# Node stage of a graph layer: one joint K and Q bank, features split between ScalarE and VectorE, 64-row table products, other stores

## What was changed

K and Q of a tile go into one PSUM bank, of which there are two. ScalarE reads it twice (exponential, positive part), and VectorE makes both features in one instruction from SBUF. The copy of the transpose moves from VectorE to ScalarE. The tables' weights are no longer put into a block-diagonal 128x128 tile: each 64-row half of a transposed tile is multiplied by itself, into one of two PSUM banks, and ScalarE copies them out in two instructions. SyncE stores both tables with one transfer and stores a transpose ahead of its tile; the zeros behind the last edge go out as 13 larger blocks, one in each of the first 13 tiles, so that each tile has one register-addressed block instead of two.

```diff
+k.ysctab = dram(k, "ysctab", [2, NPAD, D], F32)     # ytab, sctab are its halves
-pK, pV, pQ, pY, pKV, pR = ...                       # one bank each
+pKQ, pV, pKV = [bank("pKQ0"), bank("pKQ1")], bank("pV"), bank("pKV")
+pY = ...[P, 2, 512];  pR = pY[:, 1, :]
 # SyncE, tile(n, j, turn, ahead)
-    wait(sp, xt_ready, n)
-    sp.dma_start(xtab[n], xt[:, j])
-    wait(sp, q_feat, n)
+    if ahead >= 1:
+        store_x(n + 1, 1 - j)
+    wait(sp, kq_feat, n)
     sp.dma_start(qtab[n], qf[:, j, :])
     wait(sp, y_copied, n)
-    sp.dma_start(k.ytab[rows, :], ysc[:, j, 0, :])
-    sp.dma_start(k.sctab[rows, :], ysc[:, j, 1, :])
-    fill(n, 0)
-    fill(n, 1)
+    sp.dma_start(k.ysctab[:, rows, :].rearrange("a p d -> p a d"), ysc[:, j])
+    fill(n)                     # two registers, one block of 128 rows
+for n in range(WITH):           # 14; past_bins holds 13 blocks
+    if n < len(past_bins):
+        sp.dma_start(chunks[past_bins[n]], zer[:, :].unsqueeze(1).to_broadcast([P, CH, RW]))
+    tile(n, n % 2, n // 2, 2)
 # VectorE, tile
-    low = min(pK, 0);  keep(n + 1);  qlow = min(pQ, 0)
-    kf = max(pK, 0) + exps;  qf = max(pQ, 0) + qexps
+    nc.vector.scalar_tensor_tensor(out=kqf[:, j, :], in0=exps[:, j, :], scalar=1.0, in1=above[:, j, :],
+                                   op0=ALU.min, op1=ALU.add)
     ...                         # the scan and the predicated copy stay
 # ScalarE, tile
     norm(n + 2, j)
-    exps = exp(low);  qexps = exp(qlow)
+    keep(n + 1, 1 - j, turn_after(j, turn))
+    wait(act, prod_kq, n)
+    nc.scalar.activation(exps[:, j, :], pKQ[j][:, :], ACT.Exp)
+    nc.scalar.activation(above[:, j, :], pKQ[j][:, :], ACT.Relu)
     vf = copy(pV)
-    ysc = copy(pY)              # 128x512
+    for h in range(2):          # 128x256 each
+        ysc[h] = copy(pY[:, h, 0:D])
 # TensorE, tile
-    pe.wait_ge(k_feat.sem, k_feat.of(n - 1))
+    pe.wait_ge(kq_exp.sem, kq_exp.of(n - 2))
     K -> pKQ[j][:, 0:D]
-    pe.wait_ge(q_feat.sem, q_feat.of(n - 1))
     Q -> pKQ[j][:, D:2 * D]
     ...                         # add_kv(n - 1) and V as before
     for ch in range(2):
-        matmul(pY[:, ch * D:(ch + 1) * D], xt[:, j, ch, :], wg[:, ch, :, :])
+        for h in range(2):
+            half = slice(h * MUL, (h + 1) * MUL)
+            matmul(pY[:, h, ch * P:(ch + 1) * P], xt[half, j, ch, :], wg[half, ch, :, :])
```

More of the change, by code:

```diff
@@ L78, in program @@
         k.deg = ctx.enter_context(nc.sbuf_tensor("deg", [P, NT], F32))
-        k.ytab = dram(k, "ytab", [NPAD, D], F32)
-        k.sctab = dram(k, "sctab", [NPAD, D], F32)
+        k.ysctab = dram(k, "ysctab", [2, NPAD, D], F32)
+        k.ytab, k.sctab = (k.ysctab[m:m + 1].rearrange("a n d -> (a n) d") for m in range(2))
         k.xtab = dram(k, "xtab", [NT, P, D], F32)
@@ L254, in stage_nodes @@
         wq, wk, wv = sb("wq", [P, 2, D]), sb("wk", [P, 2, D]), sb("wv", [P, 2, D])
[L255 to L258, removed]
+        wg = sb("wg", [P, 2, 2, MUL])
+        exps, above, kqf = sb("exps", [P, 2, 2 * D]), sb("above", [P, 2, 2 * D]), sb("kqf", [P, 2, 2 * D])
+        kf, qf, vf = kqf[:, :, 0:D], kqf[:, :, D:2 * D], sb("vf", [P, 2, 2, P + 1])
         ysc = sb("ysc", [P, 2, 2, D])
@@ L272, in stage_nodes @@
         tile_f, past, bin_of, bin_n = sb("tile_f", [P, 8]), sb("past", [P, 8, NT]), sb("bin_of", [P, 8]), sb("bin_n", [P, 4, 8], I32)
-        count_f = sb("count_f", [P, NT + 1])
         petab, acttab = sb("petab", [P, 2, 8], I32), sb("acttab", [P, 2, 8], I32)
-        ends, ends_i, fill_at = sb("ends", [P, NT + 1, 2]), sb("ends_i", [P, NT + 1, 2], I32), sb("fill_at", [P, NT + 1, 4], I32)
+        ends, ends_i, fill_at = sb("ends", [P, NT]), sb("ends_i", [P, NT], I32), sb("fill_at", [P, NT, 2], I32)
         pT = [bank("pT0"), bank("pT1")]
-        pK, pV, pQ, pY, pKV, pR = bank("pK"), bank("pV"), bank("pQ"), bank("pY"), bank("pKV"), bank("pR")
+        pKQ, pV, pKV = [bank("pKQ0"), bank("pKQ1")], bank("pV"), bank("pKV")
+        pY = c.enter_context(nc.psum_tensor("n_pY", [P, 2, 512], F32))
+        pR = pY[:, 1, :]
         XT = 7
@@ L292, in stage_nodes @@
         xt_ready = Signal(sem("xt_ready"), lead=LEAD)
-        prod_k = Signal(sem("prod_k"), lead=LEAD)
+        prod_kq = Signal(sem("prod_kq"), lead=LEAD)
         prod_v = Signal(sem("prod_v"), lead=LEAD)
-        prod_q = Signal(sem("prod_q"), lead=LEAD)
         prod_y = Signal(sem("prod_y"), lead=LEAD)
-        k_low, k_exp, k_feat = (Signal(sem(s), lead=LEAD) for s in ("k_low", "k_exp", "k_feat"))
-        q_low, q_exp, q_feat = (Signal(sem(s), lead=LEAD) for s in ("q_low", "q_exp", "q_feat"))
+        kq_exp, kq_feat = (Signal(sem(s), lead=LEAD) for s in ("kq_exp", "kq_feat"))
         v_copied = Signal(sem("v_copied"), lead=LEAD)
@@ L303, in stage_nodes @@
         xt_stored = [Signal(sem(f"xt_stored{j}"), 16, lead=1) for j in range(2)]
-        stored = [Signal(sem(f"stored{j}"), 48, lead=1) for j in range(2)]
+        q_stored = [Signal(sem(f"q_stored{j}"), 16, lead=1) for j in range(2)]
+        stored = [Signal(sem(f"stored{j}"), 16, lead=1) for j in range(2)]
         masked, ln_ready = sem("masked"), sem("ln_ready")
@@ L326, in edge_parts @@
             yield to[P - 1:P, 0:ELAST * w], flat[(P - 1) * GP * w:k.E * w].rearrange("(p g) -> p g", p=1)
+        past_bins = range(-(-k.E // P) // CH, TILES // CH)
+        WITH = len(past_bins) + len(past_bins) % 2
+        assert WITH <= NT - 3
         with nc.Block() as block:
@@ L335, in _, with store_x @@
                 sp.dma_start(acc[0:LAST, NT - 1, :], t["x"][(NT - 1) * P:N]).then_inc(x_in[-1], 16)
-                def tile(n, j, turn, ahead):
+                def store_x(n, j):
                     wait(sp, xt_ready, n)
@@ L341, in tile, with fill @@
                                  xt[:, j, :, :].rearrange("p a b -> p (a b)")).then_inc(xt_stored[j].sem, 16)
-                    wait(sp, q_feat, n)
-                    sp.dma_start(k.qtab[bass.ds(n, 1), :, :].rearrange("a p d -> p (a d)"), qf[:, j, :]).then_inc(stored[j].sem, 16)
+                def tile(n, j, turn, ahead):
+                    if ahead >= 1:
+                        store_x(n + 1, 1 - j)
+                    wait(sp, kq_feat, n)
+                    sp.dma_start(k.qtab[bass.ds(n, 1), :, :].rearrange("a p d -> p (a d)"), qf[:, j, :]).then_inc(q_stored[j].sem, 16)
                     wait(sp, y_copied, n)
                     rows = bass.ds(n * P, P)
-                    sp.dma_start(k.ytab[rows, :], ysc[:, j, 0, :]).then_inc(stored[j].sem, 16)
-                    sp.dma_start(k.sctab[rows, :], ysc[:, j, 1, :]).then_inc(stored[j].sem, 16)
-                    fill(n, 0)
-                    fill(n, 1)
-                def fill(n, which):
+                    sp.dma_start(k.ysctab[:, rows, :].rearrange("a p d -> p a d"), ysc[:, j]).then_inc(stored[j].sem, 16)
+                    fill(n)
+                def fill(n):
                     at = []
@@ L355, in fill @@
                         at.append(nc.values_load_multi_w_load_instructions(
-                            fill_at[0:1, bass.ds(n, 1), which + 2 * h:which + 2 * h + 1].rearrange("a b c -> a (b c)"),
+                            fill_at[0:1, bass.ds(n, 1), h:h + 1].rearrange("a b c -> a (b c)"),
                             engines=[mybir.EngineType.SP], min_val=0, max_val=most,
@@ L359, in fill @@
                     sp.dma_start(spots[bass.ds(at[0], P), bass.ds(at[1], RW)], zer[:, :]).then_inc(filled, 16)
-                for x in stored + xt_stored:
+                for x in stored + q_stored + xt_stored:
                     x.credit(sp)
                 spots = k.rec.rearrange("(n q) w -> n (q w)", q=CH)
+                chunks = k.rec.rearrange("(c p q) w -> c p q w", p=P, q=CH)
                 sp.wait_ge(tabs_ready, 1)
@@ L366, in _ @@
                 sp.wait_ge(memsets, 2)
-                fill(NT, 1)
-                tiles(sp, tile)
-                for x in (stored, xt_stored):
+                store_x(0, 0)
+                for n in range(WITH):
+                    if n < len(past_bins):
+                        sp.dma_start(chunks[past_bins[n]], zer[:, :].unsqueeze(1).to_broadcast([P, CH, RW])).then_inc(filled, 16)
+                    tile(n, n % 2, n // 2, 2)
+                with sp.Fori(0, (NT - 3 - WITH) // 2) as i:
+                    for j in range(2):
+                        tile(i * 2 + (j + WITH), j, i + WITH // 2, 2)
+                for n in range(NT - 3, NT):
+                    tile(n, n % 2, n // 2, NT - 1 - n)
+                for x in (stored, q_stored, xt_stored):
                     wait(sp, x[0], NT // 2)
@@ L373, in _ @@
                 sp.wait_ge(tabs_out, 32)
-                sp.wait_ge(filled, 16 * (2 * NT + 1))
+                sp.wait_ge(filled, 16 * (NT + len(past_bins)))
             @block.gpsimd
@@ L417, in _ @@
             def _(dve):
-                for s in (xt_ready, k_low, k_feat, q_low, q_feat, picked):
+                for s in (kq_feat, picked):
```

(66 more changed lines are left out.)

## The computation

```python
xn = layernorm(x)                              # every node
# linear attention, summed over all nodes
K = elu(xn @ Wk) + 1                           # = min(exp(k), 1) + max(k, 0)
Q = elu(xn @ Wq) + 1                           # kept per node
KV, Ksum = K.T @ (xn @ Wv), K.sum(0)           # per head
# node tables of the graph convolution
ys, yv   = xs @ w1_s / 8,  xv @ w1_v / 8       # gathered later by edge
scs, scv = xs @ wsc_s / 8, xv @ wsc_v / 8      # added later by node
# edges sorted by src: a place for each edge in the table of records
```

## Baseline

| what | value |
| --- | --- |
| median of 3 runs (lowest to highest) | 3299.11 us (3293.15 to 3300.22) |
| profiled execution: its own time, its span | 3287.93 us, 3286.2 us |
| busy over the span: PE, DVE, ACT, POOL | 85%, 70%, 56%, 61% |
| tables copied, first and last start (49 tiles) | 84.7 us, 331.5 us |
| mean of one: scan L496, predicated copy L500 (DVE) | 1842 ns, 1049 ns |
| mean of one: 128x256 from PSUM, L480, L485, L488, L493, L474 (DVE) | 413 to 424 ns |
| mean of one: 128x384 add of two SBUF tiles, L1131 to L1139 of the later sums (DVE) | 552 to 559 ns |
| mean of one: 128x512 table copy L611, 128x256 copy L608, norm L592 and L593 (ACT) | 601, 355, 439, 646 ns |
| SyncE's DMA issues, mean of one: table stores L346, L347 | 333, 402 ns |

### Its profile

One profiled execution on the slowest core, in us unless ns is written; L12 is line 12 of the kernel. 1 busy time (PEld: TensorE's weight loads), 2 busy tenths in 40 slices (PEclk: granted clock), 3 DMA queues, 4 the chain that ended last, 5 costly groups with the idle time before them and its releaser, 6 DMA issues. The chain is left out here.

```text
span 3286.2 us, 59426 instructions
## 1 busy us (share of the span) xinstructions
PE 2788.8 (85%) x11626; PEld 1638.4 (50%) x11627; DVE 2295.5 (70%) x7709; ACT 1826.4 (56%) x4317; POOL 1990.0 (61%) x1957
## 2 busy tenths in 40 slices
PE   0888699999999999788988888888887954999997
PEld 0777465565556555433333333333332854566564
DVE  3888677777777777488988988888886864223222
ACT  6444455555555555477777777777775232322222
POOL 4344477777777777577777777777774225233232
PEclk9999899989999999899999999999999755999998
DMA  7444233333333333365666666666667142222210
GB/s 188 147 152 154 99 129 124 126 127 125 127 127 127 126 125 127 120 190 192 198 194 200 199 197 192 199 202 197 192 196 140 59 152 92 63 62 74 94 62 9
DMA packets 239409, 460.33 MB, mean 140 GB/s; under 512 B 54390, under 2 KB 153994, under 8 KB 239096
## 3 DMA queue, kind: packets, MB, share of 16 engines
q0 software_dynamic: 88240, 239.90, 22.6%
q1 hardware_dynamic: 149510, 218.82, 20.9%
q10 hardware_dynamic: 1600, 0.92, 0.1%
HBM read 291.03 MB, written 175.17 MB: 142 GB/s over the span
## 5 line engine op out<-in xcount | busy, mean ns | idle before, releaser
L1047 POOL DMA_INDIRECT s_y<-ytab,s_w x832 | 871.3, 1047 | 266.2 <-issue 236.9
L1170 PE MATMUL s_pO<-s_msg,s_eq 128*128 128x512 f32 x1664 | 907.8, 628 | 144.3 <-DVE s_msg L1141 110.7
L783 POOL DMA_INDIRECT rec<-e_rec,e_place x784 | 759.8, 969 | 265.1 <-issue 205.9
L1092 ACT COPY sums<-s_pO x832 | 481.8, 579 | 283.1 <-PE s_pO L1170 267.6
L1170 PEld LDWEIGHTS s_pO<-s_msg,s_eq 128*128 128x128 f32 x1664 | 296.2, 194 | 547.4 <-issue 533.2
L1131 DVE TENSOR_TENSOR s_ev<-s_y,s_w 128x384 f32<-128x384 f32 x416 | 229.6, 552 | 153.0 <-DMA s_y<-ytab,s_w 136.0
L1166 PE MATMUL s_pO<-s_zero_b 128*128 128x512 bf16 x832 | 321.9, 387 | 0.0
L948 PE MATMUL e_pW<-e_fc,e_h 64*128 64x256 f32 x1568 | 297.6, 459 | 2.7 <-DVE e_rec L877 2.7
L1073 ACT ACTIVATE s_eq<-iota,s_w 128x128 f32<-128x128 f32 x832 | 288.1, 396 | 9.8 <-DMA s_w<-rec 9.8
L876 DVE TENSOR_SCALAR e_rec<-e_pW,e_shb 128x128 f32<-128x128 f32 x392 | 136.1, 347 | 220.2 <-PE e_pW L948 219.2
L2089 PE MATMUL x_pH<-x_xT,x_w 128*128 128x489 f32 (+1 forms) x512 | 221.5, 592 | 19.3 <-ACT x_hid L1993 18.4
(11 more groups left out here) (309 smaller groups left out, 5016.2 us busy)
## 6 DMA issues: line engine op xcount, KB each, us to landing
s_w<-rec SPq DMA_DIRECT2D x208, 528.0 KB
s_y<-ytab,s_w POOLq DMA_INDIRECT x832
rec<-n_zer SPq DMA_DIRECT2D x99, 132.0 KB, 1.7
rec<-e_rec,e_place POOLq DMA_INDIRECT x784
buf<-e_zeros SPq DMA_DIRECT2D x48, 172.0 KB
x_w<-in_L_ffn_w SPq DMA_DIRECT2D x16, 512.0 KB, 5.1
x_w<-in_L_ffn_w SPq DMA_DIRECT2D x8, 1024.0 KB, 7.2
x_xb<-buf SPq DMA_DIRECT2D x8, 952.0 KB
```

The lines of the kernel that those rows point to most:

```text
L783: pool.indirect_dma_start(k.rec, bass.IndirectOffsetOnAxis(ap=place[:, j, g:g + 1], axis=0), rec[:, j, g, :], None).then_inc(sent[j].sem, 16)
L1047: pool.indirect_dma_start(y[:, s_, :], None, k.ytab, bass.IndirectOffsetOnAxis(ap=w[:, c_, q, D + 1:D + 2].bitcast(I32), axis=0)).then_inc ...
L1092: nc.scalar.copy(k.sums[:, bass.ds(to, CNT)], pO[:, bass.ds(at, CNT)]).then_inc(kept.sem, 1)
L1170: nc.tensor.matmul(pO[:, bass.ds(at[q], CNT)], eq[:, m % 4, g % 2, :], msg[:, m % 4, g % 2, 0:8, :].rearrange("p a c -> p (a c)"), start=F ...
```

## Forecast, written ahead of the run

VectorE, 89% busy, and SyncE, nearly as full, were taken to bound the node loop, then TensorE. 49 tiles x (5.14 - 4.1) = 51 us, less some 3 us, gives 3299 - 48 = 3251 us, between 3235 and 3272.

## Timing with the edit

The edit saved 1.6% of the run time.

| | before | after |
| --- | --- | --- |
| median of 4 runs (lowest to highest) | 3299.66 us (3293.15 to 3301.22) | 3241.65 us (3238.38 to 3251.17) |
| profiled execution, span | 3286.2 us | 3239.8 us |
| scan of the edges' ranks, first and last start | 84.2, 331.8 us | 80.9, 281.5 us |
| a tile, scan to scan over 48 tiles | 5.16 us | 4.18 us |
| start of the stage's last step on the edges' places | 338.0 us | 287.8 us |

The ratio is 0.9835, 95% interval 0.982 to 0.9851, or 49 to 59 us. In the two profiles the node stage ends 50.2 us earlier, and the span is 46.4 us shorter; the stages behind it, which the change leaves alone, account for the difference.

The account below looks back on a forecast made before the run.

Parts of the forecast that it names:

- the sum: Node stage: 49 tiles x (5.14 - 4.1) = 51 us, less some 3 us, giving 3299 - 48 = 3251 us.
- 3 us taken back for the first tiles: First 13 tiles: larger zero blocks share the queue with the stores, costing some 3 us of the gain.
- TensorE idled for VectorE's features: Node loop before: TensorE isn't the limit, idling 0.69 us between the transpose and K for VectorE's feature.
- nearly as full: SyncE in the loop before: nearly as full as VectorE, which is busy 89%; the change saves SyncE about 1.8 us.
- its two blocks: SyncE's two register-addressed blocks take about 2.9 us of a tile, from the tables' store to the next transpose's store.
- So TensorE becomes the limit: Node loop after: TensorE's own work, together about 4.3 us, sets the tile, falling to about 4.1 us.
- VectorE's tile: VectorE after, per tile: 1.84 + 1.05 + 0.7 + gaps, about 3.8 us.
- The 64-row product: Tables' product on TensorE: falls from 0.86 to about 0.6 us, by a similar product's 0.63 us start to start.
- The prediction's three terms: TensorE per tile: tables' product 0.86, transpose 0.38, K to the next tables' product 3.14, together about 4.3 us.
- its bound of 3.9 us a tile: ScalarE after: two reads, copies 0.36 + 0.36 + 0.8 and norm 1.1, at most 3.9 us, less by overlap.
- the rival by which its longer list would chain the tile to 5.4 us: ScalarE's in-order waits chain the tile to 5.4 us instead of 4.1, about 3312 us; slower had chance 0.04.

## Afterwards

### Why the prediction came out

**The time and the sum held.** A gain of 48 us was forecast for the whole kernel, 3251 us, with 3 us taken back for the first tiles with the larger zero blocks. Measured were 3241.65 us and a ratio of 0.9835 (49 to 59 us); the node stage ended 50.2 us earlier in the profile. From the first scan's start to the last's it took 200.6 us in place of 247.6, 47.0 less; another 3.3 us came from a loop that starts earlier (first scan at 80.9 in place of 84.2 us), which the sum didn't have. From the 16th scan (145.90 us) on a tile is 4.11 us, by the forecast 4.1. The 15 tiles ahead of it take 64.95 us, an estimated 3.3 us more than at 4.11, where 3 were forecast.

**The main cause is SyncE's list of transfers, which the prediction named only behind VectorE.** It said that TensorE idled for VectorE's features and that SyncE was "nearly as full". In fact SyncE set the tile. With SyncE's old list put back in the changed kernel (two register-addressed blocks and two table stores a tile, the transpose stored with its own tile) the tile was 5.17 us, as before, and the gain was gone (ratio 1.0068). SyncE's new list alone, put into the kernel before, ended the stage 16.6 us earlier, until VectorE's PSUM instructions held the tile at 4.82 us. The other parts alone gave 3.3 us, by a loop that starts earlier, and all together gave 50.2: the two limits lay one behind the other, and each hid the other's price. That the sum held is owed to its having relieved both. Which part of SyncE's change counts most, the block, the store or the earlier place of the transpose's store, no run shows.

The step that had SyncE short of the limit is its two blocks, put at about 2.9 us from the store of the tables to the next transpose's store. SyncE's lines in the kernel before:

```profile
275.12 1.89 SPq L359 DMA_DIRECT2D rec<-n_zer  x2
277.27 0.33 SPq L340 DMA_DIRECT2D xtab<-n_xt  x1
277.70 0.38 SPq L343 DMA_DIRECT2D qtab<-n_qf  x1
278.27 0.33 SPq L346 DMA_DIRECT2D ytab<-n_ysc  x1
278.70 0.40 SPq L347 DMA_DIRECT2D sctab<-n_ysc  x1
280.21 1.77 SPq L359 DMA_DIRECT2D rec<-n_zer  x2
282.59 0.34 SPq L340 DMA_DIRECT2D xtab<-n_xt  x1
```

From the end of the last table store (279.10) to the next transpose's store pass 3.49 us, in the tile ahead of it 3.26 (from 274.01), and the four stores take 1.83 us (277.27 to 279.10). Together that is the whole tile of 5.1 to 5.3 us, without a wait. On the other engines the sign was small, a wait of VectorE's copy for the transpose's earlier store, some 0.2 us a tile (150 to 250 us):

```profile
DVE n_xt L474 <- DMA xtab<-n_xt: 4.0, 17, 0.3
```

A block costs SyncE more than its issue: in the changed kernel from the end of the tables' store (204.52 us) to the block (205.79 us) 1.27 us pass, in which two registers are loaded and which no busy time counts.

**"So TensorE becomes the limit" failed.** TensorE lost its gaps (100.00 of 100 us busy), but with 0.43 us of its work taken out of each tile the stage ended no earlier (288.4 against 287.8 us), and TensorE began to wait for VectorE. With VectorE made lighter as well the stage ended at 275.1 us. The mis-sized term is VectorE's tile: it was put at 3.8 us with the scan at its old 1.84 us, and is 4.11, with the scan at 2.42. Before, GpSimd's marks began while VectorE was reading PSUM, 1.71 us or more ahead of the scan, and the scan kept 1.84 us. The change removed those instructions, and the scan came to begin 0.4 us behind the marks: 0.58 us went back of the 1.3 us that VectorE gained (from the first of its PSUM instructions to the scan 1.88 us in the kernel before with SyncE's new list alone, from the one that replaces them to the scan 0.59 us now). With SyncE's old list put back, the same VectorE instructions had the scan at 1.84 us again; the marks then began 2.19 us ahead of it (198.26 and 200.45 us).

The scan reads two tiles of SBUF (the ones and the marks) while GpSimd reads the bins. The Trainium skill, page "SBUF — State Buffer", section "Who interferes with whom", says that a VectorE instruction with two SBUF inputs contends with a GpSimd instruction that reads SBUF, and the trace agrees where the two begin 0.41 us apart or less. The same page of the Trainium skill, section "SBUF: two separate sides", adds that whichever starts first has the port pair for the whole instruction and the other blocks fully. In the kernel with half of V's product and most of the features left out the scan came first in some tiles, by 0.13 us, and that nearly fits: the marks took 3.70 us, 1.53 more than alone, and 1.73 us of the scan were left when they began. With the marks first, as in the changed kernel, it doesn't: the scan began 0.41 us after them and should have waited for the other 2.11 us, but took only 0.58 us more; and where it began 0.78 us or more after them neither grew, though they overlapped for up to 1.39 us. There the measurement decides. Why the distance between the two starts matters is not shown.

**The 64-row product was priced from its own row alone.** It did fall from 0.86 to 0.64 us, near the forecast 0.6. But V ahead of it grew from 0.87 to 0.96 us and the transpose behind it from 0.22 to 0.27, so TensorE saved 0.07 us a tile, not 0.25, and with the 128-row product put back the stage's end moved by 0.3 us. With the 128-row product TensorE's own work was 4.15 us. The prediction's three terms (0.86, 0.38 and 3.14) make 4.38, which it told as about 4.3: the transpose was put in at its duration (0.38 us) where its start-to-start is 0.22, and K stood in at 0.94 us, as it ran after a wait, where it takes 0.87 without one. The two errors, too much work and too large a saving, cancelled in the forecast tile of 4.1 us, and VectorE's tile happened to come out there too: that much was luck. The Trainium skill, page "TensorEngine Tiling (Array Packing)", section "Key Properties", says that a change of the tiling mode drains TensorE; the 0.09 and 0.05 us around the product agree with that.

**The rest held.** ScalarE stayed below its bound of 3.9 us a tile (busy 80.30 of 100 us, an estimated 3.3 us a tile), so the rival by which its longer list would chain the tile to 5.4 us did not come. The larger zero blocks raised the traffic in the first stretch to 249 GB/s (153 before); ScalarE's copy waited there 10.4 us in 7 tiles for the transpose's earlier store, and VectorE's features 6.0 us for ScalarE, in line with the 3.3 us that these tiles lost.

### What to carry to other kernels

Count an engine that only issues transfers as an engine: sum its list per tile from start to start, register loads included. If it has no wait at all, make its list shorter in a run of its own. The absence of waits is a sign and not a proof: TensorE had none in the changed kernel either, and wasn't the limit. When two limits lie close, try each part of a change alone: neither pays in full by itself, and the profile's small waits tell little of what lies behind. After an engine is relieved, see what its remaining instructions now run beside, and at what distance they start; here a scan that had kept clear of GpSimd's marks came to begin 0.4 us behind them and took 0.58 us more.

### What the runs showed of the hardware

- A VectorE scan of two SBUF inputs (1.84 us alone) and a GpSimd compare (2.17 us alone) cost each other time by the distance of their starts, not by overlap as such. Scan 0.13 us first: scan 1.86 and marks 3.70 us. Marks 0.05 us first: marks 2.17 and scan 2.43. Marks 0.41 us first: marks 2.52 and scan 2.42. Marks 0.78 or 1.30 us first: 2.17 and 1.84, neither grew, though they overlapped for 1.39 and 0.87 us.
- A pair of 64-row products among 128-row ones lengthened its neighbours, by 0.09 us ahead and 0.05 us behind, and so kept 0.07 us of its own gain of 0.22.
- A SyncE transfer addressed by two loaded registers issued 1.27 us after the end of the one before it, where the plain store behind it came 0.26 us after in one tile (202.16 to 202.42 us) and 0.54 us after in the next (206.12 to 206.66 us).
